# A two-layer linear/softmax attention block: the same work in another order on four engines

### What is the reference?

```python
def layer0(x, emb, src_mask, ...):
    xn = layernorm(x)
    q, k, v = xn @ Wq + bq, xn @ Wk + bk, xn @ Wv + bv
    k = where(mask, -inf, k); v = where(mask, 0, v)        # mask: src_mask == 1
    q = softmax(q, over the 32 columns of a head)
    k = softmax(k, over the 128 rows)
    attn = einsum('bhse,bhsd->bhed', k, v)                 # 32 x 32 for each head
    y = einsum('bhtd,bhed->bhte', q, attn)
    return x + out_stage(y, emb)

def layer1(x, emb, src_mask, ...):
    xn = layernorm(x)
    q, k, v = xn @ q_w + q_b, xn @ k_w + k_b, (xn @ v_w + v_b) * src_mask
    att = softmax(q k^T + (1 - src_mask) * -1e6)           # 128 x 128 for each head
    return x + out_stage(att @ v, emb)

def out_stage(y, emb):
    scale, shift = split(silu(emb) @ W_emb + b_emb)        # 1024 x 1024
    h = layernorm(y) * (1 + scale) + shift
    return silu(h) @ W_out + b_out
```

### Which lines change?

Nothing is added and nothing is left out: the calls are the same, in another order on TensorE, VectorE, ScalarE and GpSimd. SyncE, which issues loads and stores, is untouched. On TensorE the four embedding groups of layer 0 are split into two and two, with the second V product, the transposes of K, Q and x, and the K-V products between them; the transposed embedding is formed between the two products of Q with the small attention matrices. Layer 1 begins with all four groups of Q and then K. `rough(0, 0)` stands ahead of the embedding of layer 1 and `rough(0, 1)` behind it, and `out_rows(1, 1)` stands behind both. Near the end `scores(1, 1)` stands behind `times_v(1, 0, ...)` and `turn_y(2, 1)`. On ScalarE the read of the transposed Q and the scaling of x stand ahead of the upper parts of the output weights. Two waits move with the order, so that the first product that reads the upper and lower x of unit 2 is the one that waits for them.

```diff
--- before.py
+++ after.py
@@ -491,38 +491,38 @@
             lower(0, VW, 0)
             lower(0, VW, 1)
             root(1, 0)
+            k_scale(0, 0)
             root(1, 1)
-            k_scale(0, 0)
             k_scale(0, 1)
             lower(0, OW, 0)
-            lower(0, OW, 1)
-            bias_res(0)
             y_root(0, 0)
             y_root(0, 1)
-            key_offsets()
-            lower(1, KW, 0)
-            lower(1, KW, 1)
+            lower(0, OW, 1)
             k_scale(1, 0)
             k_scale(1, 1)
+            lower(1, KW, 0)
+            bias_res(0)
+            lower(1, KW, 1)
             root(2, 0)
             root(2, 1)
+            bias_res(1)
             lower(1, QW, 1)
             y_root(1, 0)
             y_root(1, 1)
-            bias_res(1)
-            bias_res(2)
+            key_offsets()
             root(3, 0)
             root(3, 1)
             v_mask(0, 0)
+            bias_res(2)
+            bias_res(3)
             v_mask(0, 1)
+            lower(1, OW, 0)
             y_root(2, 0)
-            lower(1, OW, 0)
             lower(1, OW, 1)
             v_mask(1, 0)
             v_mask(1, 1)
             y_root(2, 1)
             y_root(3, 0)
-            bias_res(3)
             y_root(3, 1)
         @block.scalar
@@ -681,101 +681,101 @@
             for c in range(2):
                 nc.scalar.copy(w_hi[:, KW, c], raw[:, 0, c * D:(c + 1) * D]).then_inc(first_upper, 1)
             upper(0, KW, 1)
+            rows_upper(1)
             upper(0, QW, 0)
-            rows_upper(1)
+            upper(0, QW, 1)
             rows_upper(0)
-            upper(0, QW, 1)
             nc.scalar.activation(cond_t[:], cols[:, COND:NCOLS], ACT.Tanh, scale=0.5).then_inc(cond_tanh_done, 1)
             upper(0, VW, 0)
             wide_load(0)
             upper(0, VW, 1)
+            x_norm(1, 0)
             k_expose(0, 0)
             k_expose(0, 1)
+            q_expose(0, 0)
+            q_expose(0, 1)
             k_read(0, 0)
+            x_norm(1, 1)
             k_read(0, 1)
-            q_expose(0, 0)
-            x_norm(1, 0)
-            q_expose(0, 1)
-            x_norm(1, 1)
-            upper(0, OW, 0)
-            copy_embedding(0)
-            upper(0, OW, 1)
             q_read(0)
             x_scale(1)
             x_upper(1)
+            copy_embedding(0)
+            upper(0, OW, 0)
             y_norm(0, 0)
+            upper(0, OW, 1)
             y_norm(0, 1)
-            upper(1, KW, 0)
             k_expose(1, 0)
             k_expose(1, 1)
+            upper(1, KW, 0)
             tanh(0, 0)
+            upper(1, KW, 1)
+            tanh(0, 1)
             u_upper(0, 0)
-            tanh(0, 1)
+            u_upper(0, 1)
+            k_read(1, 0)
+            upper(1, QW, 0)
             q_expose(1, 0)
-            upper(1, KW, 1)
-            upper(1, QW, 0)
             upper(1, QW, 1)
-            u_upper(0, 1)
+            q_expose(1, 1)
+            k_read(1, 1)
             upper(1, VW, 0)
-            q_expose(1, 1)
-            upper(1, VW, 1)
-            k_read(1, 0)
             x_norm(2, 0)
-            k_read(1, 1)
             x_norm(2, 1)
             q_read(1)
             last_attn_blocks()
             x_scale(2)
             x_upper(2)
             y_norm(1, 0)
-            y_norm(1, 1)
-            k_out(0, 0)
+            upper(1, VW, 1)
+            q_out(0, 0)
             act.wait_ge(v_read, 2 * PAIRS)
             act.wait_ge(res_biased, 2 * PAIRS)
             wide_load(1)
-            q_out(0, 0)
-            k_out(0, 1)
-            q_out(0, 1)
+            y_norm(1, 1)
             tanh(1, 0)
             u_upper(1, 0)
+            k_out(0, 0)
+            q_out(0, 1)
+            k_out(0, 1)
             tanh(1, 1)
+            x_norm(3, 0)
             u_upper(1, 1)
             copy_embedding(1)
-            x_norm(3, 0)
+            x_norm(3, 1)
             for j in range(HC):
                 expose(0, 0, j)
-            x_norm(3, 1)
             x_scale(3)
             x_upper(3)
             expose(0, 1, 0)
             expose(0, 1, 1)
             expose(0, 1, 2)
+            yT_copy(2, 0)
             upper(1, OW, 0)
             expose(0, 1, 3)
-            yT_copy(2, 0)
-            k_out(1, 0)
             y_norm(2, 0)
             q_out(1, 0)
+            k_out(1, 0)
             k_out(1, 1)
+            upper(1, OW, 1)
             q_out(1, 1)
             tanh(2, 0)
-            upper(1, OW, 1)
+            yT_copy(2, 1)
             u_upper(2, 0)
-            yT_copy(2, 1)
             expose(1, 0, 0)
             expose(1, 0, 1)
             expose(1, 0, 2)
             expose(1, 0, 3)
+            yT_copy(3, 0, 0)
             y_norm(2, 1)
+            yT_copy(3, 0, 1)
             expose(1, 1, 0)
             expose(1, 1, 1)
-            yT_copy(3, 0, 0)
             tanh(2, 1)
-            yT_copy(3, 0, 1)
             expose(1, 1, 2)
             expose(1, 1, 3)
+            yT_copy(3, 1, 0)
             u_upper(2, 1)
-            yT_copy(3, 1, 0)
             yT_copy(3, 1, 1)
             z_second(0)
             tanh(3, 0, 0)
@@ -1076,7 +1076,7 @@
                     weights_ready(pe, 1, KW)
                 elif f % 2 == 0 and p == 1:
                     pe.wait_ge(exp_done, HC + f // 2 + 1)
-                _, last = by_columns(bank_a, KW, f, True, PAIRS + p if f == 0 else None)
+                _, last = by_columns(bank_a, KW, f, True, PAIRS + p if (p, f) == (1, 0) else None)
                 if f % 2:
                     last.then_inc(k_done, 1)
@@ -1089,7 +1089,7 @@
                     weights_ready(pe, 1, QW)
                 elif f % 2 == 0:
                     pe.wait_ge(exp_done, HC + C // 2 + f // 2 + 1)
-                _, last = by_columns(bank_b, QW, f, True)
+                _, last = by_columns(bank_b, QW, f, True, PAIRS if (p, f) == (0, 0) else None)
                 if f % 2:
                     last.then_inc(q_done, 1)
@@ -1211,31 +1211,31 @@
             q0(0, 0)
             q0(0, 1)
             v_rows(0, 0)
-            v_rows(0, 1)
-            turn_k(0)
             embed(0, 0)
             embed(0, 2)
+            v_rows(0, 1)
+            turn_x(1, 0)
+            turn_k(0)
+            turn_q(0)
+            turn_x(1, 1)
+            v_times_k(0, 0)
+            v_times_k(0, 1)
             embed(0, 4)
             embed(0, 6)
-            v_times_k(0, 0)
-            v_times_k(0, 1)
-            turn_q(0)
-            turn_x(1, 0)
-            turn_x(1, 1)
+            q_times_attn(0, 0)
             turn_embedding(0)
-            q_times_attn(0, 0)
+            k0(1, 0)
             q_times_attn(0, 1)
-            k0(1, 0)
-            q0(1, 0)
             k0(1, 1)
             turn_y(0, 0)
+            v_rows(1, 0)
             turn_y(0, 1)
+            q0(1, 0)
             q0(1, 1)
-            v_rows(1, 0)
-            v_rows(1, 1)
+            turn_k(1)
             out_rows(0, 0)
             out_rows(0, 1)
-            turn_k(1)
+            v_rows(1, 1)
             turn_q(1)
             v_times_k(1, 0)
             v_times_k(1, 1)
@@ -1243,40 +1243,40 @@
             turn_x(2, 1)
             q_times_attn(1, 0)
             q_times_attn(1, 1)
+            q1(0, 0)
+            q1_part(0, 2)
+            q1_part(0, 3)
             k1_part(0, 0)
-            q1_part(0, 2)
-            q1(0, 0)
+            turn_y(1, 0)
             k1_part(0, 1)
+            turn_y(1, 1)
             k1(0, 1)
-            turn_y(1, 0)
-            q1_part(0, 3)
-            turn_y(1, 1)
             v_rows(2, 0)
+            out_rows(1, 0)
             rough(0, 0)
-            out_rows(1, 0)
-            out_rows(1, 1)
-            turn_max(0, 0)
-            rough(0, 1)
             embed(1, 0)
             embed(1, 2)
             embed(1, 4)
             embed(1, 6)
+            rough(0, 1)
+            turn_max(0, 0)
+            out_rows(1, 1)
+            v_rows(2, 1)
             scores(0, 0)
             turn_max(0, 1)
-            v_rows(2, 1)
             turn_x(3, 0)
             turn_x(3, 1)
+            turn_embedding(1)
             scores(0, 1)
             for j in range(HC):
                 times_v(0, 0, j)
             k1(1, 0)
             q1(1, 0)
             turn_back(2, 0)
-            turn_embedding(1)
+            q1(1, 1)
             k1(1, 1)
-            q1(1, 1)
+            v_rows(3, 0)
             turn_y(2, 0)
-            v_rows(3, 0)
             rough(1, 0)
             v_rows(3, 1)
             rough(1, 1)
@@ -1284,14 +1284,14 @@
             for j in range(HC):
                 times_v(0, 1, j)
             scores(1, 0)
+            turn_max(1, 1)
             turn_back(2, 1)
-            turn_max(1, 1)
             out_rows(2, 0)
-            scores(1, 1)
-            turn_y(2, 1)
             for j in range(HC):
                 times_v(1, 0, j)
             turn_back(3, 0, 0)
+            turn_y(2, 1)
+            scores(1, 1)
```

(68 more changed lines are left out.)

### What does the profiler show before the change?

The page is one execution under the profiler, slowest core; times in us unless marked ns, Lnnn a source line. Parts: engine busy times, 40 slices in busy tenths (PEclk is TensorE's granted clock), DMA queues, the critical chain, the costliest instruction groups (busy, mean ns, idle before and its releaser), DMA issues.

```text
span 181.8 us, 4518 instructions; the slowest of 8 cores (176.5 to 181.8 us)
## 1 busy us (share of the span) xinstructions
PE 159.4 (88%) x1558; PEld 134.0 (74%) x1558; DVE 123.0 (68%) x274; ACT 74.8 (41%) x127; POOL 73.1 (40%) x105
## 2 busy tenths in 40 slices
PE   5999599992999998857999699999999989994793
PEld 5899378662999886647998586579999768672573
DVE  4697977745777999957804988734063885477782
ACT  3086211348112559275135320389307305571350
POOL 6400984006944899760382502150016730206300
PEclk9999969997599999995899999999999999999999
DMA  4899998069991003603033300600000000100013
GB/s 129 239 310 260 398 362 283 7 197 243 316 366 41 0 0 119 231 0 115 4 115 115 119 2 0 234 2 4 4 0 0 0 4 5 59 4 0 0 63 115
DMA packets 6390, 20.30 MB, mean 112 GB/s; under 512 B 976, under 2 KB 1232, under 8 KB 6368
## 3 DMA queue, kind: packets, MB, share of 16 engines
q1 hardware_dynamic: 5790, 18.91, 31.6%
q10 hardware_dynamic: 578, 1.10, 1.9%
HBM read 18.96 MB, written 1.05 MB: 110 GB/s over the span
## 4 chain that ended last, share of the span: by engine, by line
PE 53%; DVE 17%; DMA 10%; issue 10%; ACT 3%; SPq 2%; POOL 2%; DVEq 1%; ACTq 0%; POOLq 0%
PE bank_a L867 10%; DMA res<-x 7%; PE bank_b L867 6%; PE bank_t L825 3%; DMA raw<-stream 3%; PE bank_b L825 3%; PE bank_t L1060 3%; DVE shift_q L1425 2%; DVE w_lo L1357 2%; PE bank_y L1001 2%; PE bank_b L1023 2%; PE bank_y L1023 2%; DVE yz L1508 2%; PE bank_t L1001 2%; DVE u_lo L1526 2%
## 5 line engine op out<-in xcount | busy, mean ns | idle before, releaser
L441 POOL TENSOR_TENSOR w_lo<-raw,w_hi 128x512 fp32r<-128x512 f32 x18 | 25.6, 1445 | 25.2 <-ACT w_hi L537 25.2
L412 POOL TENSOR_TENSOR y_rstd<-y_moments,eps 128x1 f32<-128x1 f32 x8 | 2.7, 333 | 40.1 <-DVE y_moments L1494 40.1
L537 ACT CAST w_hi<-raw 128x1024 fp32r<-128x1024 f32 x15 | 15.4, 1044 | 5.8 <-DMA raw<-stream 5.7
L556 ACT ACTIVATE yz<-yz,y_shift,y_rstd 128x512 f32<-128x512 f32 x6 | 4.9, 816 | 27.4 <-POOL y_shift L419 27.4
L1508 DVE TENSOR_SCALAR yz<-bank_y,film 128x128 f32<-128x128 f32 x22 | 7.5, 402 | 9.5 <-PE bank_y L1009 9.5
L427 POOL TENSOR_TENSOR res<-res,wide_rows 128x512 f32<-128x512 f32 x8 | 12.1, 1537 | 4.1 <-DMA wide_rows<-wide 4.1
L867 PE MATMUL bank_a<-xT_hi,w_hi 128*128 128x256 f32 x48 | 13.7, 312 | 0.0
L867 PE MATMUL bank_a<-xT_hi,w_lo 128*128 128x256 f32 x48 | 13.0, 299 | 0.0
L1357 DVE TENSOR_TENSOR w_lo<-raw,w_hi 128x1024 fp32r<-128x1024 f32 x7 | 11.5, 1659 | 0.0
L867 PEld LDWEIGHTS bank_a<-xT_hi,w_hi 128*128 128x128 f32 x48 | 10.2, 213 | 0.2 <-issue 0.2
L796 PE MATMUL bank_a<-ident 128*128 128x128 f32 x56 | 8.5, 323 | 1.9 <-POOL ident L473 1.9
(11 more groups left out here) (264 smaller groups left out, 491.1 us busy)
## 6 DMA issues: line engine op xcount, KB each, us to landing
raw<-stream SPq DMA_DIRECT2D x32, 512.0 KB, 8.8
wide_rows<-wide ACTq DMA_DIRECT2D x2, 512.0 KB, 6.0
out<-res SPq DMA_DIRECT2D x3, 256.0 KB, 2.1
res<-x SPq DMA_DIRECT2D x2, 256.0 KB, 4.2
res<-x SPq DMA_DIRECT2D x1, 512.0 KB, 12.6
out<-res SPq DMA_DIRECT2D x2, 128.0 KB, 1.9
key_less<-key_row SPq DMA_DIRECT2D x3, 8.0 KB
cols_sb<-cols ACTq DMA_DIRECT2D x1, 46.0 KB, 4.3
```

Source lines behind the costliest of these rows:

```text
L441: nc.gpsimd.tensor_tensor(out=w_lo[:, m, 2 * h + j], in0=raw[:, slot_of(i), j * D:(j + 1) * D], in1=w_hi[:, m, 2 * h + j].bitcast(F32), op ...
L537: nc.scalar.copy(w_hi[:, m, 2 * h:2 * h + 2].rearrange("p c d -> p (c d)"), raw[:, slot_of(i)]).then_inc(w_upper, 1)
```

### How fast was the old version?

| | |
|---|---|
| median of three executions | 183.41 us (182.87 to 184.89) |
| the profiled execution | 183.45 us, span of its slowest core 181.8 us (core 1) |
| spans of the 8 cores | 176.5 to 181.8 us |
| granted TensorE clock, mean of a core | 0.943 to 0.990 |
| PE, DVE, ACT, POOL busy, core 1 | 88%, 68%, 41%, 40% |
| chain of waits by engine, core 1 | PE 53%, DVE 17%, DMA 10%, issue 10%, ACT 3% |
| PE busy, 0 to 40 us / 40 to 100 us / 100 to 182 us | 35.67 / 51.87 / 71.82 us |

### Did it help?

Faster: a run takes 6.4% less time than it did.

| | before | after |
|---|---|---|
| median of four executions | 183.78 us (182.87 to 184.89) | 172.60 us (170.89 to 174.81) |
| ratio, 95% interval | | 0.936 (0.924 to 0.949) |
| spans of the 8 cores | 176.5 to 181.8 us | 168.1 to 171.3 us |
| mean of the 8 spans | 178.7 us | 169.4 us |
| PE busy, mean of the 8 cores | 156.8 us | 153.9 us |

The change takes 11.2 us off, three times what was forecast. The means of the last rows are taken over all cores of the profiled executions. TensorE executes the same 1558 matmuls in both, so its 2.9 us less of busy time come with the higher clock; the other 6.3 us of the 9.3 us in the mean span are idle time that is gone. In some executions the cores of one die run at a lower clock and take some per cent longer, and the ratios leave these out while the medians do not.

A forecast was written before the change was run, and what follows sets the result against it. TensorE, busy 88% of the span, was taken as the bound. At most 3.35 + 2.6 + 1.8 = 7.8 us gained, less about 2, 1 and 1 us, left about 3.6: 179.8 us, 8 times in 10 between 176.5 and 184.0.

The forecast's parts named there:

- the sign: Whole kernel: faster, with chance 0.63 for faster by over 1%, 0.20 within 1%, 0.17 slower by over 1%.
- the largest loss lies in layer 0: Layer 0: ScalarE stands 2.96 us for the output weights' load, and TensorE then waits 2.26 us and 1.09 us.
- 3.35 us of waiting for the embedding and the transposed Q should mostly go: Layer 0, TensorE: ScalarE reads Q and scales x first, so most of 3.35 us idle time goes.
- About 2 us of new waiting for the lower x should come: Layer 0: VectorE has attention blocks ahead of the lower x, the first K product of pair 1 before them; 2 us lost.
- 2.6 us were lost to the slow clock: Behind the layer 0 waits, TensorE's clock is 0.83 over 20 us; 2.6 us lost to it counted as possible gain.
- the V product of layer 1 should no longer wait for its lower weights: Start of layer 1: two K groups now stand ahead of the V product, so its 1.81 us wait should go.
- a bias that GpSimd adds ahead of the lower Q weights: GpSimd: the bias comes before the lower Q weights in the new order; 1 us lost.
- the last scores behind a transpose of y: Near the end, where TensorE is busy only 6.96 of 10 us: scores behind the transpose cost 1 us.
- The feared wait for exponentials: Tail: last scores wait for normalised y, their exponentials stand bare before the last products; part of the rival's 3 us new tail.
- The rival that was named: Layer 0 waits only change place; 3 us of new tail against 1 us gained gives 185.4 us; over 1% slower: 0.17.

### Why was the prediction too small, and what made the kernel faster?

Parts of the gain are given here in the mean span of the 8 cores of the profiled executions: 178.7 us before, 169.4 us after, 9.3 us in all.

**The main cause** is that TensorE stands less in wait for other engines in layer 0, with a higher granted clock after the waits that are gone. With the new order in layer 0 alone, and the old one behind it, the mean span was 170.8 us: 7.9 of the 9.3 us. It has two stages.

*The embedding stage, 3.3 us.* What counts in the first 48 us is when VectorE has formed the lower part of the second pair's normalised x, which the K product of that pair needs. In the kernel before this was at 47.4 us, in the new one at 42.5 us (means of the 8 cores). With the new order in this stage alone it was at 42.3 us, and the kernel took 178.46 us against 183.0 us. With only the first calls of VectorE and four of ScalarE reordered it was at 46.5 us and no gain could be measured (ratio 0.999, 0.995 to 1.004); with only ScalarE's calls around the output weights reordered it was at 46.3 us and 0.8 us were gained. The whole stage changes mainly three engines: TensorE transposes x between other work instead of behind all four embedding groups, ScalarE scales it and reads Q before it takes the output weights, and VectorE forms its lower part before it reads the embedding. Neither of the two smaller changes came near the whole; TensorE's order was not tried by itself, and which of the three carries most was not taken apart.

*The rest of layer 0, 4.6 us,* from the second K product to the products of Q with the attention matrices of pair 1: from 175.4 us with only the embedding stage in the new order to 170.8 us with all of layer 0. TensorE's wait of 1.36 us for V went, since the old order had the read of V on VectorE behind the output stage of pair 0, and two waits of 0.66 and 0.70 us for the lower part of the output stage's input became one of 0.79 us for its upper part. In the mean idle time of TensorE fell from 18.8 to 16.4 us, and its busy time, for the same products, from 156.6 to 154.4 us. Of the latter 1.7 us lie in the stretch after the products of Q, and there the granted clock of 75 to 85 us rose: between 0.66 and 0.83 with only the embedding stage in the new order, and 1.00 on seven of the 8 cores with all of layer 0. The orders of all engines changed together there, so which call carries this was argued from the traces and not tried.

**The rest, 1.4 us,** lies in layer 1. In the ratios it is not clear of the noise (0.942 to 0.961 without it, 0.924 to 0.949 with it). It can't be divided further: with the last third alone put back the kernel took 177.46 us, more than with all of layer 1 put back, through a new wait of 2.67 us for the normalised x and the return of one of 2.31 us for the last unit's normalised y.

**Right: the sign, and that the largest loss lies in layer 0.** The forecast placed it in the embedding stage, at 3.35 + 2.6 - 2 = 4 us, and that stage alone took 4.5 us off the kernel's time. But the rest of layer 0 gave at least as much (4.6 against 3.3 us in the mean span, 2.5 against 2.4 per cent in the ratios), and the terms of the 4 us met the number by chance:

- *3.35 us of waiting for the embedding and the transposed Q should mostly go.* Both waits went. This term was right.
- *About 2 us of new waiting for the lower x should come.* It was 0.3 us. TensorE waited for other things instead, 0.68 us for x and 1.10 us for the attention blocks, so 2.1 us in all: the right amount for another reason. Of its two halves, priced at 1.76 us each from the old trace, the first took 0.69 us, as it began ahead of GpSimd's subtractions; the second took 1.78 us.
- *2.6 us were lost to the slow clock.* This was far too much, as most of it lay in front of a wait. In the kernel before core 0 ran this stretch at 1.00 and core 1 at 0.67 (40 to 50 us). Timeline of TensorE, core 0, then core 1:

```profile
40.88 1.14 PE L1001 MATMUL bank_y<-attn,q_expT 128*128 128x132 f32 x8 [1.53 <-ACT q_expT L596]
45.76 0.71 PE L867 MATMUL bank_a<-xT_lo,w_hi 128*128 128x256 f32 x4 [1.89 <-DVE xT_lo L1348]
```

```profile
44.92 2.10 PE L1001 MATMUL bank_y<-attn,q_expT 128*128 128x132 f32 x8 [1.09 <-ACT q_expT L596]
50.27 0.64 PE L867 MATMUL bank_a<-xT_lo,w_hi 128*128 128x256 f32 x4
```

From the Q product to the lower x core 0 needed 3.0 us and then waited 1.89 us; core 1 needed 5.35 us and did not wait. But the lower x ended at 49.93 us on core 1, so at core 0's pace TensorE would have stood waiting for it there, and the slow clock cost about 0.3 us. On core 7 (0.66) it cost about 1.1 us, and the other six cores waited 0.7 to 2.5 us for the lower x whatever their clock. So the 2.6 us could be collected only together with an earlier lower x. The kernel with 20 filler products ahead of the transposed embedding raised this clock to 1.00 and took 183.24 us, no change, but its filler also delayed the stage.

**Wrong: what stands behind the embedding stage.** This is the step that failed. The forecast had 1.8 us gained, as the V product of layer 1 should no longer wait for its lower weights, and 2 us lost, 1 us for a bias that GpSimd adds ahead of the lower Q weights and 1 us for the last scores behind a transpose of y, so about nothing; measured were 11.2 - 4.5 = 6.7 us of the kernel's time, 6.0 us in the mean span.

- It had no term at all for the rest of layer 0, where every engine's order changes and 4.6 us were gained. The waits stood in the trace before: in the mean of the 8 cores 1.27 us for the lower part of the output stage's input, 1.13 us for V and 0.59 us for x.
- The V product's wait was read from the slowest core. In the mean it fell from 1.11 to 0.91 us, so it gave 0.2 us and not 1.8.
- The lower Q weights behind GpSimd's bias cost no wait, where 1 us was set for it.
- The tail got shorter, not longer. The transposes of the last unit's y waited 2.32 us for VectorE's normalisation in the kernel before, and in the new one not at all; timeline of TensorE, before and after:

```profile
167.82 0.63 PE L1009 MATMUL bank_y<-ident,yz 128*128 128x128 f32 x4 [2.32 <-DVE yz L1498]
```

```profile
153.42 0.43 PE L1183 MATMUL bank_a<-prob,v 128*32 128x128 f32 x8 [0.46 <-ACT prob L651]
...
157.68 0.60 PE L1009 MATMUL bank_y<-ident,yz 128*128 128x128 f32 x4
```

The feared wait for exponentials is there, but it is 0.46 us, and in four pieces 1.0 us; by then y is ready. VectorE's normalisation also stands ahead of a lower part there, no longer behind it. From those transposes to the end the mean is 13.7 us after 14.3 us.

The forecast's sum is slightly off too: 7.8 us gained at most, less 2, 1 and 1 us, is 3.8 us, where it took 3.6.

**The rival that was named,** waits in layer 0 that only change place, is real for single engines: with only the start of VectorE and ScalarE in the new order the first wait of 2.08 us went and the time stayed at 182.57 us (ratio 0.999). It fails for the engines together.

### What carries over to other kernels?

Ask for the operand that a stage is really waiting for, and compare its time on several cores. In front of such a wait the slow clock cost only the time by which TensorE came later than the operand, 0.3 us of 2.6 on the slowest core here; taking it away by itself could buy no more than that. Read a wait on all cores before it becomes a term: the one of 1.81 us on the slowest core was 0.88 us on six others. When an order changes on all engines, put a price on every stretch between two marks, not only on the longest waits of the old trace; a stretch without a term is a forecast of zero. And expect such orders to be coupled: the old order of the last third behind the new middle was slower (177.46 us) than the old order of all that follows layer 0 (175.29 us).

### What did the runs show of the hardware?

The same VectorE subtraction, 128 x 512 with both inputs in SBUF, took 0.69 us and right behind it 1.78 us, the second while GpSimd ran its own subtraction on SBUF operands; in the kernel before the halves took 1.74 and 1.76 us on core 1, where GpSimd was subtracting and then adding a bias all the while:

```profile
43.80 3.90 POOL L441 TENSOR_TENSOR w_lo<-raw,w_hi 128x512 fp32r<-128x512 f32 x3
47.66 3.42 POOL L427 TENSOR_TENSOR res<-res,wide_rows 128x512 f32<-128x512 f32 x2
46.51 1.74 DVE L1345 TENSOR_TENSOR xT_lo<-xt,xT_hi 128x512 fp32r<-128x512 f32 x1 [1.16 <-ACT xT_hi L563]
48.17 1.76 DVE L1348 TENSOR_TENSOR xT_lo<-xt,xT_hi 128x512 fp32r<-128x512 f32 x1
```

The Trainium skill, page "SBUF — State Buffer", section "SBUF: two separate sides", says that such a VectorE operation and a GpSimd operation that reads SBUF share one pair of ports, that the first to start holds it to its end and that the other waits. The trace agrees with that: 0.69 against 1.74 to 1.78 us. In the new kernel GpSimd's subtraction began at 42.20 us and took 1.28 us, and VectorE's second one, begun at 42.24 us, ended 0.54 us behind it. An order that starts VectorE's work before GpSimd's thus also makes it shorter; how much of the gain this is was not measured by itself.

The cores also came closer together: in the profiled executions they spread over 5.3 us before (176.5 to 181.8) and over 3.2 us after (168.1 to 171.3). Since the slowest counts, the time fell by 11.2 us where the mean span fell by 9.3 us.
